# Scores of a graph-attention slot made and masked one step earlier, and the last layer's second product moved ahead of a down matmul

## What was changed

For a slot j = k+2 the dots move on VectorE from blocks 6 and 7 of step k to block 1 of step k; TensorE spreads them right after the aggregates of block 1; ScalarE makes the scores after the Gelus of blocks 3 and 4, and VectorE masks them in blocks 6 and 7, behind the second cut of the last layer. In block 1 of the next step the exponentials are then the first piece of the slot. The products of the dots go into `gf` and `scratch` instead of `prob`, so the Gelu of block 2 waits for them, and the turning of the hidden rows (which writes `tb`) waits for the scores. GpSimd makes the masks one step earlier, and the output scaling of the last layer moves from block 3 to block 5. On TensorE the last layer's product `features` stands in front of the `down` product of block 0 instead of behind it.

```diff
 # GpSimd, step(k)
-                if is_first(k + 2):
+                if is_first(k + 3):
                     for t in range(2):
-                        masks(batch(k + 2), t)
+                        masks(batch(k + 3), t)
...
-                if is_first(k + 2):
+                if is_first(k + 3):
                     for t in range(2, NT):
-                        masks(batch(k + 2), t)
+                        masks(batch(k + 3), t)
 # ScalarE
             def scores(k, t):
+                j = k + 2
                 if t == 0:
-                    act.wait_ge(sj_out, ffns(k + 2))
-                    if ffns(k + 1):
-                        act.wait_ge(agg_out, NT * ffns(k + 1))
-                ac.activation(prob[:, t, :], sj[:, :], ACT.Prelu, bias=source[:, (k + 1) % 2, t:t + 1],
+                    act.wait_ge(sj_out, ffns(j + 1))
+                    if ffns(j):
+                        act.wait_ge(agg_out, NT * ffns(j))
+                ac.activation(prob[:, t, :], sj[:, :], ACT.Prelu, bias=source[:, j % 2, t:t + 1],
                               alpha=SLOPE).then_inc(score_made, 1)
...
+                        if f == 2 and is_ffn(k + 2):
+                            act.wait_ge(dots_done, ffns(k + 3))
                         bias, y = b1_col[:, l * FT + f:l * FT + f + 1], fb[f % 2][:, :]
...
                     if f == 1:
                         if cut_pair(k - 1) is not None:
                             copy_agg_T(*cut_pair(k - 1))
-                        if is_ffn(k + 1):
-                            for t in range(NT):
-                                scores(k, t)
...
-                    if f == 3 and put_out(k) is not None:
+                    if f in (3, 4) and is_ffn(k + 2):
+                        scores(k, 2 * f - 6)
+                        scores(k, 2 * f - 5)
+                    if f == 5 and put_out(k) is not None:
                         last_output(put_out(k))
 # VectorE
             def masked_scores(k, t):
-                j = k + 1
+                j = k + 2
...
-            def dots(k, n):
+            def dots(k):
                 j = k + 2
                 l, b = slot(j)
-                if l == 0 and n == 0:
+                if l == 0:
                     dve.wait_ge(x_loaded[b % HELD], 16 * (b // HELD + 1))
-                for t in range(NT):
-                    v.tensor_tensor_reduce(out=prob[:, 2 * n + t // 2, t % 2 * D:(t % 2 + 1) * D], in0=feat[b % HELD][:, t, :],
-                                           in1=attn_b_w[:, l, n, :], scale=1.0, scalar=0.0, op0=ALU.mult,
-                                           op1=ALU.add, accum_out=dot[:, j % 2, n, t:t + 1])
-                if n == 1:
+                dve.drain()
+                for n in range(2):
+                    for t in range(NT):
+                        v.tensor_tensor_reduce(out=gf[:, n, t % 2 * D:(t % 2 + 1) * D] if t < 2 else
+                                               scratch[:, t % 2 * D:(t % 2 + 1) * D],
+                                               in0=feat[b % HELD][:, t, :],
+                                               in1=attn_b_w[:, l, n, :], scale=1.0, scalar=0.0, op0=ALU.mult,
+                                               op1=ALU.add, accum_out=dot[:, j % 2, n, t:t + 1])
                     dve.drain()
-                    v.tensor_scalar(source[:, j % 2, :], dot[:, j % 2, 0, :], attn_bias[:, l:l + 1], None, ALU.add)\
-                     .then_inc(dots_done, 1)
+                v.tensor_scalar(source[:, j % 2, :], dot[:, j % 2, 0, :], attn_bias[:, l:l + 1], None, ALU.add)\
+                 .then_inc(dots_done, 1)
...
+            def follows(k):
+
+                return is_ffn(k - 1) and is_ffn(k + 2) and batch(k - 1) == batch(k + 2)
...
                     if f == 1:
-                        if is_ffn(k + 1):
-                            for t in range(NT):
-                                masked_scores(k, t)
+                        if is_ffn(k + 2) and not follows(k):
+                            dots(k)
...
                         if is_ffn(k - 1):
                             ffn_moments(k)
                             ffn_output(k)
+                        if is_ffn(k + 2) and follows(k):
+                            dots(k)
...
                     if f == 6:
                         if cut_pair(k) is not None:
                             cut_second_eight(*cut_pair(k))
                         if is_ffn(k + 2):
-                            dots(k, 0)
+                            masked_scores(k, 0)
+                            masked_scores(k, 1)
                     if f == 7:
...
-                        if is_ffn(k + 2):
-                            dots(k, 1)
                         if cut_pair(k) is not None:
                             b, t = cut_pair(k)
                             cut_first_eight(b, t + 1)
                             cut_second_eight(b, t + 1)
-                            if t == 2:
+                        if is_ffn(k + 2):
+                            masked_scores(k, 2)
+                            masked_scores(k, 3)
+                        if cut_pair(k) is not None:
+                            if cut_pair(k)[1] == 2:
...
 # TensorE
             def targets(k):
                 j = k + 2
                 pe.wait_ge(dots_done, ffns(j + 1))
                 if ffns(j):
-                    pe.wait_ge(hTh_done, DT * ffns(j))
-                    pe.wait_ge(hTl_done, DT * ffns(j))
+                    pe.wait_ge(pT_copied, NT * ffns(j))
...
             def turn_hidden(k):
                 rows = feat[batch(k + 1) % HELD]
                 pe.wait_ge(att_norm, ffns(k + 2))
+                if is_ffn(k + 2):
+                    pe.wait_ge(score_made, NT * ffns(k + 3))
...
                     if is_ffn(k):
                         if f + 2 < FT:
                             up(k, f + 2)
-                        down(k, f)
                     if f == 0 and ended(k) is not None:
                         features(ended(k))
+                    if is_ffn(k):
+                        down(k, f)
...
+                    if f == 1 and is_ffn(k + 2):
+                        targets(k)
                     if f == 5 and is_ffn(k + 1):
                         turn_hidden(k)
...
                 if is_ffn(k + 1):
                     up(k + 1, 1)
-                if is_ffn(k + 2):
-                    targets(k)
```

## The computation

```python
for l in range(3):                                  # "slots" (l, b) of the kernel
    si = x @ attn_w[l, :d]; sj = x @ attn_w[l, d:]   # "dots"
    s = si[:, :, None] + sj[:, None, :] + attn_b[l]
    s = where(s >= 0, s, 0.2 * s)                    # "scores"
    s = where(mask, s, -inf)                         # "masked scores"
    h = layernorm(x + softmax(s) @ x, g1[l], beta1[l])
    x = layernorm(h + gelu(h @ W1[l] + b1[l]) @ W2[l] + b2[l], g2[l], beta2[l])
x = _layernorm(x_in + x)
Wh = x @ W                                           # last layer
e = leaky_relu(Wh @ a1 + (Wh @ a2).T, 0.2), masked
p = softmax(e); p = where(p < 16th largest of its row, 0, p)
out = _layernorm(x + elu(p @ Wh))
```

## The kernel as it stood

| | value |
|---|---|
| time, median of 3 runs | 2186.54 us (2183.6 to 2190.06) |
| the profiled execution: its own time, its span | 2189.98 us, 2188.1 us |
| TensorE matmul busy | 1897.4 us (87%) |
| VectorE busy | 1662.1 us (76%) |
| ScalarE busy | 1263.5 us (58%) |
| GpSimd busy | 463.4 us (21%) |
| mean granted TensorE clock | 0.958 of full speed |

### Profiler output for the unedited kernel

How to read it: one execution, slowest core, us unless ns; L and a number is a source line. 1 busy time by engine, 2 the same in 40 slices (tenths; PEclk the granted TensorE clock), 3 DMA queues, 4 the chain that set the end, 5 groups by cost and what they waited for, 6 DMA issues and landing times.

```text
span 2188.1 us, 33491 instructions
## 1 busy us (share of the span) xinstructions
PE 1897.4 (87%) x11492; PEld 1668.2 (76%) x11492; DVE 1662.1 (76%) x5158; ACT 1263.5 (58%) x2278; POOL 463.4 (21%) x516
## 2 busy tenths in 40 slices
PE   2779999989999998999999899999999999997573
PEld 2668888878788787878878788887888878786462
DVE  3567878788787877878787887878887787776664
ACT  2456656556565665656566565657556556655353
POOL 2220322211222221122222112222211221111110
PEclk9789999999999999999999999999999999998786
DMA  5101010101010010101001010100101000000010
GB/s 159 49 20 39 4 20 3 20 1 33 11 32 11 3 40 1 32 11 32 10 4 39 1 33 11 32 11 3 39 1 32 11 13 11 3 20 12 10 22 19
DMA packets 51580, 46.98 MB, mean 21 GB/s; under 512 B 13778, under 2 KB 49874, under 8 KB 51412
## 3 DMA queue, kind: packets, MB, share of 16 engines
q0 software_dynamic: 26112, 18.88, 6.3%
q1 hardware_dynamic: 25300, 25.98, 3.7%
HBM read 46.94 MB, written 8.39 MB: 25 GB/s over the span
## 4 chain that ended last, share of the span: by engine, by line
PE 42%; DVE 23%; ACT 20%; issue 7%; DVEq 6%; DMA 1%; POOLq 1%; POOL 0%; SPq 0%; ACTq 0%
PE ab L838 13%; PE fb L881 10%; PE yb L900 8%; DVE gl L693 5%; PE ab L851 5%; ACT prob L447 4%; DVE prob L641 4%; PE tb L784 4%; ACT prob L431 3%; ACT L447 3%; DVE feat L588 2%; PE ab L859 2%; DVE feat L582 2%; ACT last_prob L441 2%; DVE stats_att L577 2%
## 5 line engine op out<-in xcount | busy, mean ns | idle before, releaser
L693 DVE TENSOR_TENSOR gl<-gf,gh 128x512 fp32r<-128x512 f32 x384 | 268.3, 699 | 323.8 <-ACT gf L496 285.2
L900 PE MATMUL yb<-w2h,gh 128*128 128x256 f32 x1536 | 438.1, 285 | 60.5 <-DVE gl L693 60.3
L495 ACT ACTIVATE gh<-fb,b_col 128x512 fp32r<-128x512 f32 x384 | 264.4, 689 | 356.2 <-PE fb L881 349.3
L900 PE MATMUL yb<-w2h,gl 128*128 128x256 f32 x1536 | 429.4, 280 | 0.0
L900 PE MATMUL yb<-w2l,gh 128*128 128x256 f32 x1536 | 429.0, 279 | 0.0
L838 PE MATMUL ab<-feat,prob 128*128 128x256 f32 x1536 | 371.0, 397 | 22.0 <-ACT prob L458 22.0
L900 PEld LDWEIGHTS yb<-w2h,gh 128*128 128x128 f32 x1536 | 288.4, 188 | 86.1 <-DVE gl L693 74.2
L838 PEld LDWEIGHTS ab<-feat,prob 128*128 128x128 f32 x1536 | 297.1, 199 | 72.2 <-issue 32.5
L900 PEld LDWEIGHTS yb<-w2l,gh 128*128 128x128 f32 x1536 | 289.0, 188 | 13.5
L900 PEld LDWEIGHTS yb<-w2h,gl 128*128 128x128 f32 x1536 | 288.7, 188 | 0.0
L881 PE MATMUL fb<-hTh,w1h 128*128 128x512 f32 x768 | 266.6, 428 | 11.7 <-ACT gf L496 11.6
(11 more groups left out here) (106 smaller groups left out, 3394.0 us busy)
## 6 DMA issues: line engine op xcount, KB each, us to landing
feat<-in_x SPq DMA_DIRECT2D x16, 512.0 KB, 3.8
mask<-in_adj POOLq DMA_DIRECT2D x16, 512.0 KB, 5.7
feat<-in_x POOLq DMA_DIRECT2D x16, 512.0 KB, 6.1
out<-feat SPq DMA_DIRECT2D x16, 512.0 KB, 2.9
feat<-in_L_gnn_W SPq DMA_DIRECT2D x12, 512.0 KB, 4.5
mask<-in_adj POOLq DMA_DIRECT2D x64, 32.0 KB, 2.2
attn_b_w<-in_L_gnn_attn_w SPq DMA_DIRECT2D x1, 768.0 KB
g_b<-in_L_gnn_g SPq DMA_DIRECT2D x2, 384.0 KB
```

The source lines that it names most:

```text
L495: ac.activation(gh[:, hidden(k, f), :], y, ACT.Gelu, bias=bias)
L693: v.tensor_tensor(gl[:, f % 2, :], gf[:, f % 2, :], gh[:, hidden(k, f), :].bitcast(f32), ALU.subtract).then_inc(gl_done, 1)
L900: last = te.matmul(rows, g[:, i, t * P:(t + 1) * P], w[:, l, f, :], start=False, stop=(f == FT - 1 and n == 2), skip_group_check=True)
```

## On the chip

Change in run time: -4.3%.

| | before | after |
|---|---|---|
| time, median | 2187.52 us (2183.6 to 2190.06) | 2094.2 us (2090.61 to 2095.59) |
| ratio, 95% interval | | 0.9572 (0.9553 to 0.9592) |
| profiled execution: its own time, its span | 2189.98 us, 2188.1 us | 2095.59 us, 2093.6 us |
| TensorE busy, share of the span | 1897.4 us, 87% | 1867.4 us, 89% |
| VectorE busy | 1662.1 us | 1665.2 us |

Nearly all of the 93 us come from the middle of the run, where the steps repeat in periods of three. Between the bias matmuls of slots (0,4) and (0,15), 11 periods apart, the trace has 1397.2 us before and 1307.4 us after: 8.2 us a period. The start (up to slot (0,4)) is alike within 0.2 us, and the end is 4.6 us shorter.

A forecast was written before the change was run, and what follows sets the result against it. TensorE was taken to bound the middle; 1.9 + 1.9 + 1.2 + 1.2 = 6.2 us a period over some 13 periods gave 80 us, less about 15: 65 us net, 2121 us, 8 in 10 between 2093 and 2155 us.

The forecast's parts named there:

- the one that held TensorE's waits for `gl` to be fixed: On VectorE, dots and masking trade places at nearly equal length, so the 4.9 us of waits for gl stay.
- the one that took off a loss: Drains added to the dots and a crowded ScalarE in blocks 3 to 5 should take back about 15 us.
- The scores come off the chain in one step of three: Step with the last layer's scores: four ScalarE scores (2.31 us) leave the path ahead of the exponentials, saving 1.9 us.
- The product starts earlier: Step with the last layer's second product: product, splitting of its result and exponentials move up by about 1.9 us.
- the slow aggregate behind the wait: Product step's first aggregate takes 3.17 us against 1.97 us elsewhere; with less idling most of that 1.2 us returns.
- The cut in front of dots or masking: At the end of two steps the cut now stands in front of dots or masking, saving 2 x 0.6 us.
- the way to slower: Block 2's Gelu waits for dots, or block 6's masking delays gl, 0.6 us per slot; near 2215 us; slower 0.05.
- the first two terms: Scores off the chain, 1.9 us a period; product started earlier, 1.9 us, plus most of 1.2 us from its aggregate.

## Looking back

### Why the prediction was right about the direction and too small in size

The change made the kernel faster, 2187.5 to 2094.2 us; 2121 us was forecast, with a range from 2093 to 2155 us. The direction was right, and three of the five terms of the sum were right in kind. Two terms were wrong, the one that held TensorE's waits for `gl` to be fixed and the one that took off a loss, and the gain came out 27 us larger than forecast. That the time still lies in the range, by 1.2 us, is owed to the width of the range and not to the sum.

**The main cause.** TensorE bounds the middle of the run, where steps repeat in periods of three: one with the last layer's scores, one between, one with the last layer's second product. The gain is idle and slow time of TensorE that went: over nine periods, which gained 71.8 us, its waits fell by 50.5 us and its busy time, with the same instructions, by 21.5 us. It has several sources, and moving the scores off ScalarE's path is not the largest. Over 11 periods of the middle, which gained 89.8 us, the parts cost, each undone by itself in the changed kernel:

- The last layer's second product back behind the down matmul: 31.7 us. With it in front, its result is ready one down matmul earlier, ScalarE splits it and reaches the exponentials before TensorE needs them, and a wait of 1.7 us goes. With the wait go half-rate stretches of TensorE's clock: with the product put back, seven of the 11 periods have one, five behind this wait and two behind a wait for `gl` in the step before it, and such a period is 1.6 us longer. Done alone in the kernel before, the same move gained 35 us of the whole time.
- The masking back in front of the last layer's cut on VectorE, where the dots had stood: 20.4 us, two waits of 0.74 us a period.
- Some 2 us of passes back on ScalarE in front of the exponentials, where the scores had stood: 19.5 us, all of it in the step with the last layer's scores.

The three sum to 71.6 us, and GpSimd's masks put back one step later cost 2.4 us more; if the parts add, 16 us of the middle are left.

**Step by step.**

- *The scores come off the chain in one step of three, worth 1.9 us a period.* Right in kind, and a little less. With about 2 us of passes put back, the step with the last layer's scores grew by 1.67 us, and the other two did not grow: in the step with the second product the passes end while ScalarE still waits for the product, and in the step between the exponentials are early. The 1.9 us counted TensorE's wait of 0.62 us for ScalarE's copy of the turned probabilities as gone; 0.34 us of it stay.
- *The product starts earlier, worth 1.9 us, and the slow aggregate behind the wait gives back most of 1.2 us.* Right: 3.1 us were counted, and the step with the product grew by 2.94 us with the move undone and shrank by 2.78 us with the move done alone. In the kernel before, the granted clock was 1.00 up to the wait, 0.76 and then 0.62 in the stretches after it; in the changed kernel it was 1.00 throughout. The Trainium skill, "TensorE: Matmul & The Clock Gate", section "Part 1: The HAM clock gate (the "warmup" mystery)", says that the gate drops TensorE from 2.4 to 1.2 GHz when it has been idle and lifts it again with activity. By that rule the trace agrees, with 0.62 granted behind 1.7 us of waiting.
- *The cut in front of dots or masking saves two waits of 0.6 us.* Right in kind, sized too small: with the masking put back in front of the cut, two waits of 0.74 us came back and the period grew by 1.83 us. The spreading of the dots stood between TensorE's up matmul and the wait for the cut and hid part of it; once it had left, the waits would have been 0.74 us each rather than 0.6 us. That the masking in front makes it so was measured; that the spreading had hidden the rest is read from the order of the instructions.
- *The 4.9 us a period in which the down matmuls wait for `gl` (VectorE's difference of the two Gelu passes) stay, because dots and masking trade places at equal length.* Wrong. Over nine periods these waits fell from 44.4 to 29.4 us, 1.7 us a period. With GpSimd's masks made one step later again they were 33.2 us, so the masks' new time accounts for 3.8 us of the 15. For the remaining 11.2 us the trace offers a reason that no run isolated: the spreading of the dots, some 0.4 us of TensorE, now stands behind the aggregates, where VectorE is already at work on their result. From the end of the aggregates to the turns of the hidden rows it is 11.53 us where it was 11.08 us, so VectorE, which sets the time of `gl` in blocks 6 and 7, has that much more room in each of three steps. The sizes fit: what the four undone parts leave of the gain is 0.36, 0.46 and 0.54 us in the three steps, nearly the same in each and about the length of the spreading. This is the likeliest home of the 16 us that the runs leave, and it stays argued.
- *Drains and a crowded ScalarE take back 15 us.* Wrong. In the changed kernel TensorE waits, in the nine periods, for `gl` (29.4 us, less than before) and for the copies (11.7 us, less than before) and for nothing else; no new wait appeared. ScalarE, which took two scores each behind the Gelus of blocks 3 and 4, still waits 0.39 us for TensorE's up product before the Gelus of block 5.

The 27 us are, roughly, these: 15 us taken off that were not lost, some 18 us of waits for `gl` that were held to be fixed (1.7 us in 11 periods), and some 7 us of waits for the cut (0.6 us in 11 periods). Against that stand 12 us from counting 13 periods of 6.2 us where 11 gained (the start gained nothing). The end of the run gained 4.6 us that nobody counted, and the first two terms fell short by some 4 us in 11 periods; these two cancel.

**What was held to be the way to slower** did not occur. The Gelu of block 2, which waits for the dots, never held up TensorE in the middle, since VectorE made the dots first in block 1 while TensorE was busy with block 1: ScalarE's idle time before that Gelu is 0.01 us on the mean. Nor did the masking hold back `gl`, whose waits fell.

### What to carry to other kernels

Moving work off one engine's path gains only in the steps where that engine's path ends the wait: four scores on ScalarE stood in front of the exponentials in every step, and in two of three they cost nothing. Look, in each kind of step, at what ends the wait of the engine that bounds, and move that; here one matmul group put in front of another was worth more (31.7 us) than taking the scores out of the way (19.5 us). Then ask what the pieces that had stood in the gap (a spreading, a masking) were hiding, and where they can stand in the shadow of another engine's work.

### What the runs showed of the hardware

- A wait of 1.7 us does not always halve TensorE's clock. In the kernel before, TensorE waited 1.7 us once a period for the exponentials and a half-rate stretch followed in six of 11 periods; it waited 1.7 us once a period for `gl`, late in the step before, and a half-rate stretch followed in three. With only the second product put back behind the down matmul it was five and two of 11, and a period with such a stretch was 1.6 us longer. In the changed kernel the waits of 1.7 us for `gl` remain, and no half-rate stretch was recorded in the middle; the runs don't tell why.
- Two passes of VectorE with two inputs in SBUF were slower (2.02 and 2.01 us against 1.67 us for four pieces) in the step in which GpSimd's passes over the third and fourth mask tile ran beside them, and moved with these when they moved. Not every overlap costs: one of the two passes took 1.69 us with 1.04 us of a mask pass beside it. The Trainium skill, "SBUF — State Buffer", section "Who interferes with whom", states that a VectorE instruction with two SBUF inputs contends with a GpSimd instruction that reads SBUF; its section "SBUF: two separate sides" adds that the one that starts first gets the shared ports for the whole instruction and the other fully blocks. The trace agrees that they interfere. It shows a loss of 0.35 us beside mask passes of about 2 us, which is far less than a full block.
